# The end of a fused Mamba-2 and MXFP4 kernel: last block's reload, gate and quantiser rearranged

### What is the reference?

```python
x = L0_attn_u                                  # (2, 4096, 256) f32
# layer 1: pre-norm, Mamba-2 (SSD), 32 heads of 8, 64 states
xBCzA = layernorm(x) @ W_in.T                  # x, B, C, z, A of every token
xBC = causal_conv4(xBC) + conv_b
dt = softplus(A_log)
Y_diag = einsum(C, B, exp(segsum(-dt)), x)     # inside a chunk
states = scan over chunks
Y_off = einsum(C, states, exp(cumsum(-dt)))    # from the chunks before
y = Y_diag + Y_off + D * x
x = x + (y * silu(z + z_bias)) @ W_out.T
# layer 2: pre-norm, linear with MXFP4 fake quantisation
h = layernorm(x)
# per 32 values: e = floor(log2(max|h|)); scale = 2**(e-2) * 2**(0.5*tanh(4*delta))
# q = round(clip(h/scale, -6, 6)) to the FP4 grid; h_q = scale * q
x = x + h_q @ w_q.T + bias
```

### Which lines change?

For the last block alone:

- The reload is issued in two parts, `load_last(0)` for channels 0 to 127 (with `ECS` and the residual `UC`) from slot 12 of the last block, and `load_last(1)` for channels 128 to 255 after the last store. The gate still waits for both.
- The gate's four steps (`e_gate`) and the quantiser's three GpSimd steps (`e_quantised`) run on VectorE.
- The second half gets a bank (`psT`) and a buffer (`MM`) of its own, and its projection no longer waits for the first half's residual sum.
- TensorE computes the last pair's outputs in front of the transposes of block 14's second half.

```diff
...
         QE = sb("QE", [P, 3, 2 * NQB])
         XQ = sb("XQ", [P, 2 * D], BF16)
         XQT = sb("XQT", [P, 2 * KT, P], BF16)
+        QXE = [QX[:, :], MM[:, :]]
         POW = sb("POW", [P, NSUB])
         SPARE = sb("SPARE", [P, 1])

...
         psY = ps[2][:, 1, 4 * Q:7 * Q]
         psT = ps[3][:, 0, :]
         psG = ps[3][:, 1, :]
+        psE = [psG, psT]
         psN3 = psN.rearrange("n (a c) -> n a c", c=CS)
         psW = [ps[2][:, 0, :], ps[2][:, 1, :], psT]
         psGb = psG.bitcast(BF16)[:, 0:512]
+        psEb = [psGb, psT.bitcast(BF16)[:, 0:512]]
+
+        def bank(b, i):
+            return i if b == NBLK - 1 else 0

         ld_const, ld_fb, ld_rc = sem("ld_const"), sem("ld_fb"), sem("ld_rc")
         ld_sel, ld_o, ld_f = sem("ld_sel"), sem("ld_o"), sem("ld_f")
...
                                     "bits0 clamp0 up0 q0 amax1 expo1 step1 inv1 fac1 "
                                     "out0 bits1 clamp1 up1 q1 out1", lead=1)
         q_pool = Steps(sem("q_pool"), "xs0 clip0 xq0 xs1 clip1 xq1", lead=1)
+        e_dve = Steps(sem("e_dve"), "yo0 yd0 yx0 gate0 yo1 yd1 yx1 gate1 xs0 clip0 xq0 "
+                                    "xs1 clip1 bits1 clamp1 up1 q1 xq1 out1")
         c_act = Steps(sem("c_act"), "xqt0 xqt1", lead=1)
         n_act = Steps(sem("n_act"), "norm0 norm1", lead=1)
         c_pe = Steps(sem("c_pe"), "wot0 wot1 xqt0 ffn0 xqt1 ffn1", lead=1)
...
         blk = ctx.enter_context(nc.Block())
         N_CONST, N_SEL, N_O, N_CX, N_CW = 6, 2 * NSUB, 3, 4, 4
         N_RC = 8
+
+        def y_loaded(b):
+
+            return ((b + 1) * Y_DMAS + (2 if b == NBLK - 1 else 0)) * 16

         def at(i):
             return bass.ds(i, 1)
...
                 sync.wait_ge(c_dve.sem, c_dve.after("res1", b - 1))
                 sync.dma_start(UC, u_v[b]).then_inc(ld_uc, 16)

+            def load_last(ct):
+
+                b = NBLK - 1
+                for e in range(2):
+                    sync.wait_ge(st_y[e].sem, st_y[e].done((b * (NP // 2) + (NP // 2 if ct else 5)) * YST_DMAS))
+                if ct == 0:
+                    sync.wait_ge(c_pe.sem, c_pe.after("wot1", b - 1))
+                    sync.wait_ge(a_pool.sem, a_pool.after("gz", b))
+                    for k in range(2):
+                        heads = ecs_d[b][k * (NH // 2):(k + 1) * (NH // 2)].unsqueeze(1)
+                        sync.dma_start(ECS[:, k, :], heads.broadcast_to([NH // 2, HD, T])).then_inc(ld_y, 16)
+                for half in range(2):
+                    cols = slice(half * HT, (half + 1) * HT)
+                    pairs = yo_d[b].rearrange("j (s r) t -> s j r t", s=NSUB)[:, ct * (NP // 2):(ct + 1) * (NP // 2)]
+                    for s in range(2):
+                        sync.dma_start(YO[half][:, ct, s * P:(s + 1) * P],
+                                       pairs[half * 2 + s, :, 0:16, :]).then_inc(ld_y, 16)
+                    sync.dma_start(YD[half][:, ct, :], yd_d[b][ct * P:(ct + 1) * P, cols]).then_inc(ld_y, 16)
+                if ct == 0:
+                    sync.wait_ge(c_dve.sem, c_dve.after("res1", b - 1))
+                    sync.dma_start(UC, u_v[b]).then_inc(ld_uc, 16)
+
             def store_c(b, half):
-                sync.wait_ge(c_dve.sem, c_dve.after(f"out{half}", b))
+                if b == NBLK - 1 and half:
+                    sync.wait_ge(e_dve.sem, e_dve.after("out1", 0))
+                else:
+                    sync.wait_ge(c_dve.sem, c_dve.after(f"out{half}", b))
                 sync.dma_start(out_v[b][half], XR[half].rearrange("p (s d) -> p s d", s=2)).then_inc(st_out[half].sem, 16)

             def body(b, p, a=True, c=True, tail=True, ln=True):
...
                         store_c(b - 2, 0)
                     if v == 6 and a:
                         store_sums(b + 1)
+                    if v == 12 and not a:
+                        load_last(0)
                     if v == 9 and tail:
                         store_c(b - 2, 1)
                     if v == 9 and not c:
...
             run_blocks(sync, body)
             store_y(NBLK - 1, NP - 2, NG - 2)
             store_y(NBLK - 1, NP - 1, NG - 1)
-            load_c(NBLK - 1)
+            load_last(1)
             store_c(NBLK - 2, 0)
             store_c(NBLK - 2, 1)
             store_c(NBLK - 1, 0)
...
                 dve.wait_ge(ld_uc, (b + 1) * 16)
                 dve.wait_ge(st_out[i].sem, st_out[i].done(b))
                 dve.wait_ge(c_pe.sem, c_pe.after(f"wot{i}", b))
-                v_.tensor_tensor(XR[i], psG, UC[:, 2 * i:2 * i + 2, :].rearrange("p s d -> p (s d)"), ALU.add
+                v_.tensor_tensor(XR[i], psE[bank(b, i)], UC[:, 2 * i:2 * i + 2, :].rearrange("p s d -> p (s d)"), ALU.add
                                  ).then_inc(c_dve.sem, 1)

             def c_stats(b, i):
...

             def c_out(b, i):
                 dve.wait_ge(c_pe.sem, c_pe.after(f"ffn{i}", b))
-                v_.tensor_tensor(XR[i], psG, XR[i], ALU.add).then_inc(c_dve.sem, 1)
+                v_.tensor_tensor(XR[i], psE[bank(b, i)], XR[i], ALU.add).then_inc(
+                    e_dve.sem if bank(b, i) else c_dve.sem, 1)
+
+            def e_then(ins, name):
+                ins.then_inc(e_dve.sem, 1)
+                dve.wait_ge(e_dve.sem, e_dve.after(name, 0))
+
+            def e_gate(b, p, i):
+
+                cols = slice(i * HT, (i + 1) * HT)
+                dve.wait_ge(ld_y, y_loaded(b))
+                e_then(v_.tensor_tensor(YO[i], YO[i], ECS[:, :, cols], ALU.mult), f"yo{i}")
+                e_then(v_.tensor_tensor(YO[i], YO[i], YD[i], ALU.add), f"yd{i}")
+                dve.wait_ge(h_pool.sem, h_pool.after("xs", b))
+                e_then(v_.tensor_tensor(YO[i], YO[i], XC[p][:, :, cols], ALU.add), f"yx{i}")
+                dve.wait_ge(a_pool.sem, a_pool.after("gz", b))
+                v_.tensor_tensor(YO[i], YO[i], GZ[p][:, :, cols], ALU.mult).then_inc(e_dve.sem, 1)
+
+            def e_quantised(b, i):
+                x = QXE[i]
+                dve.wait_ge(n_act.sem, n_act.after(f"norm{i}", b))
+                exponents(c_then(b), str(i), x)
+                c_then(b)(v_.tensor_scalar(q_inv, q_inv, FS[:, 2, 2 * NQB:2 * NQB + 1], None, ALU.mult), f"fac{i}")
+                e_then(v_.tensor_tensor(split(x), split(x), q_inv.unsqueeze(2).broadcast_to([P, 2 * NQB, QB]), ALU.mult),
+                       f"xs{i}")
+                e_then(v_.tensor_scalar(x, x, 6.0, -6.0, ALU.min, ALU.max), f"clip{i}")
+                then = e_then if i else c_then(b)
+                then(v_.tensor_scalar(QM[:, :].bitcast(I32), x.bitcast(I32), EXPONENT, None, ALU.bitwise_and), f"bits{i}")
+                round_clamp(then, str(i))
+                then(v_.scalar_tensor_tensor(x, QM[:, :], MAGIC, x, ALU.mult, ALU.add), f"up{i}")
+                then(v_.scalar_tensor_tensor(x, QM[:, :], -MAGIC, x, ALU.mult, ALU.add), f"q{i}")
+                dve.wait_ge(c_pe.sem, c_pe.after("xqt0", b) if i else c_pe.after("xqt1", b - 1))
+                v_.tensor_tensor(split(XQ[:, :]), split(x), q_step.unsqueeze(2).broadcast_to([P, 2 * NQB, QB]), ALU.mult
+                                 ).then_inc(e_dve.sem, 1)

             def o_then(ins, name):
                 ins.then_inc(o_dve.sem, 1)
...
             round_down(c_then(NBLK - 2), "1")
             c_out(NBLK - 2, 1)
             t = NBLK - 1
+            e_gate(t, 1, 0)
+            e_gate(t, 1, 1)
             c_res(t, 0)
             c_stats(t, 0)
             c_sums(t, 0)
             c_res(t, 1)
             c_stats(t, 1)
             c_sums(t, 1)
-            c_exponents(t, 0)
-            c_binade(t, 0)
-            round_up(c_then(t), "0")
-            round_down(c_then(t), "0")
-            c_exponents(t, 1)
+            e_quantised(t, 0)
+            e_quantised(t, 1)
             c_out(t, 0)
-            c_binade(t, 1)
-            round_up(c_then(t), "1")
-            round_down(c_then(t), "1")
             c_out(t, 1)

         @blk.gpsimd
...
             def c_step(b, name, p, i):
                 cols = slice(i * HT, (i + 1) * HT)
                 if name == "yo":
-                    pool.wait_ge(ld_y, (b + 1) * (Y_DMAS * 16))
+                    pool.wait_ge(ld_y, y_loaded(b))
                     ins = g_.tensor_tensor(YO[i], YO[i], ECS[:, :, cols], ALU.mult)
                 elif name == "yd":
                     pool.wait_ge(c_pool.sem, c_pool.after(f"yo{i}", b))
...
             run_blocks(pool, body)
             q_clip(NBLK - 2, 1)
             q_times(NBLK - 2, 1)
-            for i in range(2):
-                for name in ("yo", "yd", "yx", "gate"):
-                    c_step(NBLK - 1, name, 1, i)
+            pool.sem_inc(c_pool.sem, 8)
             for i in range(2):
                 c_root(NBLK - 1, i)
-            for i in range(2):
-                q_scale(NBLK - 1, i)
-                q_clip(NBLK - 1, i)
-                q_times(NBLK - 1, i)

         @blk.scalar
         def _(act):
...
```

(40 more changed lines are left out.)

### What did one profiled run look like?

How to read it: one execution, slowest core, us unless ns; L and a number is a source line. 1 busy time by engine, 2 the same in 40 slices (tenths; PEclk the granted TensorE clock), 3 DMA queues, 4 the chain that set the end, 5 groups by cost and what they waited for, 6 DMA issues and landing times.

```text
span 1935.4 us, 83266 instructions
## 1 busy us (share of the span) xinstructions
PE 1687.5 (87%) x36194; PEld 1340.3 (69%) x36194; DVE 1438.1 (74%) x2623; ACT 1334.3 (69%) x2398; POOL 1217.2 (63%) x1208
## 2 busy tenths in 40 slices
PE   3888989999898999989899998989999898999872
PEld 2666767777676777767677776767777676777751
DVE  4776778786777878778787877878787787878662
ACT  5765777676767767677776767777676777767540
POOL 2454666757666675866667576666758666665643
PEclk8898999999999999999999999999999999999985
DMA  6000202121020211202021120202012020212101
GB/s 155 22 22 14 81 17 80 27 60 47 22 78 22 80 26 49 58 22 77 22 81 27 46 60 20 79 22 81 26 47 61 21 78 22 70 27 64 28 21 59
DMA packets 174052, 92.98 MB, mean 48 GB/s; under 512 B 78585, under 2 KB 169466, under 8 KB 173690
## 3 DMA queue, kind: packets, MB, share of 16 engines
q1 hardware_dynamic: 172420, 87.28, 16.3%
q10 hardware_dynamic: 1270, 0.38, 0.1%
HBM read 51.43 MB, written 36.18 MB: 45 GB/s over the span
## 4 chain that ended last, share of the span: by engine, by line
PE 36%; DVE 23%; ACT 19%; POOL 8%; issue 8%; DMA 4%; SPq 2%; ACTq 0%; DVEq 0%; POOLq 0%
PE ps L1398 19%; DVE TAP L507 5%; DVE BC L504 5%; ACT TAP L1095 5%; ACT BC L1087 4%; DVE MM L526 4%; PE ps L1381 4%; POOL BC L817 3%; PE ps L1452 3%; DMA yo_d<-YSB 3%; ACT LM L1105 3%; PE ps L1430 2%; PE ps L1518 2%; PE ps L1441 2%; PE ps L1468 2%
## 5 line engine op out<-in xcount | busy, mean ns | idle before, releaser
L817 POOL TENSOR_TENSOR BC<-BC,TAP 128x512 f32<-128x512 f32 x512 | 663.5, 1296 | 532.6 <-DVE TAP L507 528.1
L1398 PE MATMUL ps<-UT,WALL 128*128 128x260 f16 x6912 | 868.0, 275 | 90.9 <-DVE TAP L507 88.5
L1398 PEld LDWEIGHTS ps<-UT,WALL 128*128 128x128 f16 x6912 | 641.2, 98 | 230.3 <-DVE TAP L507 115.2
L1087 ACT ACTIVATE BC<-ps,PAR 128x512 f32<-128x512 f32 x512 | 397.9, 777 | 416.0 <-PE ps L1398 414.5
L504 DVE SCALAR_TENSOR_TENSOR BC<-ps,PAR,BC 128x512 f32<-128x512 f32 x512 | 381.6, 745 | 113.3 <-ACT TAP L1095 110.7
L507 DVE SCALAR_TENSOR_TENSOR TAP<-ps,PAR,TAP 128x512 f32<-128x512 f32 x544 | 403.5, 742 | 0.0
L1095 ACT ACTIVATE TAP<-ps,PAR 128x512 f32<-128x512 f32 x544 | 369.7, 680 | 0.2 <-POOL BC L817 0.2
L515 DVE TENSOR_TENSOR_SCAN SCR<-D,ps 128x144 f32<-128x144 f32 x256 | 115.8, 452 | 188.6 <-PE ps L1430 187.4
L526 DVE TENSOR_TENSOR MM<-ps,LM 128x512 f32<-128x512 f32 x256 | 176.6, 690 | 83.6 <-ACT LM L1105 83.5
L1452 PEld LDWEIGHTS ps<-BC 64*64 64x64 f32 x8192 | 144.7, 135 | 82.1 <-POOL BC L817 58.1
L1452 PE MATMUL ps<-BC 64*64 64x64 f32 x8192 | 179.3, 225 | 24.6 <-ACT YSB L1111 14.3
(11 more groups left out here) (152 smaller groups left out, 1932.9 us busy)
## 6 DMA issues: line engine op xcount, KB each, us to landing
yo_d<-YSB SPq DMA_DIRECT2D x256, 64.0 KB
LNU<-in_L_attn_u SPq DMA_DIRECT2D x16, 512.0 KB, 6.7
yd_d<-YSB SPq DMA_DIRECT2D x256, 32.0 KB
EU<-ecs_d SPq DMA_DIRECT2D x32, 256.0 KB
YDO<-yo_d SPq DMA_DIRECT2D x128, 64.0 KB
YDO<-yd_d SPq DMA_DIRECT2D x32, 256.0 KB
EU<-in_L_attn_u SPq DMA_DIRECT2D x16, 512.0 KB
out<-XRB SPq DMA_DIRECT2D x32, 256.0 KB, 2.2
```

The costliest lines, as they stand in the source:

```text
L817: g_.tensor_tensor(dst, dst, TAP[tile][:, :], ALU.add).then_inc(f_pool.sem, 1)
L1087: a_.activation(halves(dst), tap(src, 3), ACT.Identity, bias=par[:, 4:5], scale=par[:, 3:4]).then_inc(f_act.sem, 1)
L1398: i = mm(dst, w[:, k, wp, :], utp[:, k, up, cols], start=n == 0, stop=n == KT * len(PARTS) - 1, skip_group_check=quadrant)
```

### What were the times without the change?

| what | value |
|---|---|
| time, median of 3 (range) | 1936.96 us (1933.9 to 1942.21) |
| profiled execution's own time | 1937.22 us |
| its span | 1935.4 us |
| busy PE / DVE / ACT / POOL | 87% / 74% / 69% / 63% of the span |
| gate of the last block on GpSimd | 1895.17 to 1905.95 us |
| first, second projection of the last block on PE | 1900.72 us, 3.37 us; 1906.10 us, 2.94 us |
| last sum on VectorE | 1932.09 us, 0.69 us |

### What was expected?

The prediction took one serial chain to bound the last 55 us; reload, gate, projections and quantiser shorten the span by about 16.8 us, less 1 us for extra loads, giving 1921 us, range 1916 to 1928.

### Faster or slower?

Faster: a run takes 1.1% less time than it did.

| what | before | changed |
|---|---|---|
| time, median of 6 runs (range) | 1939.51 us (1933.9 to 1942.53) | 1917.97 us (1914.7 to 1920.92) |
| ratio, 95% interval | | 0.9891 (0.9873 to 0.9909) |
| span of the profiled execution | 1935.4 us | 1917.7 us |
| its own time | 1937.22 us | 1919.5 us |
| mean granted clock of TensorE in it | 0.972 | 0.978 |

The ratio is a gain of 21.1 us (17.6 to 24.6); the two profiled executions differ by 17.7 us in their spans. The time lies inside the range that was forecast. The experiments with a ratio were timed against the kernel before again, 1938.82 us (median of 12); the two without one are single executions.

A forecast was written before the change was run, and what follows sets the result against it.

The forecast's parts named there:

- Outputs ahead of the transposes: Start of the reload: the outputs' copy starts near 1878 us and not at 1881.95, 4 us gained.
- Half of the loads moved into the last block: Reload: six of twelve load issues of 0.59 us drop out, 3.5 us; the gate starts near 1887.3 us.
- Gate and projections: After the reload: four steps save 2.3 us, the second projection follows the first directly; quantiser begins near 1898.6, not 1910.84.
- Quantiser: Last block: two halves of about 5.9 us on VectorE, without GpSimd hand-overs, end near 1910.3 us against 1927.07.
- The loads in the last block: Last block: 1 us taken off the gain for the extra loads moved there.
- the worst case: Last block's thirteenth slot: nine issues and 1.25 MB delay row loads and stores some 6 us in three slots; 1939 us.

### Why was the prediction right?

**The cause.** The last block's end is one serial chain with little beside it, so what leaves the chain leaves the time. From the end of the last masked scores to the end of the kernel it took 58.67 us before and 41.21 us after; these 17.46 us are the shortening of the profiled span (1935.4 to 1917.7 us) but for 0.2 us. The forecast had 16.8 us for it. Half of the gain, 8.7 us, is the reload of the last outputs, from 18.4 to 9.7 us; the gate with its projections gave 4.1 us and the quantiser 4.6 us. With the new reload alone, put into the kernel before, the time fell by 8.9 us (ratio 0.9954, 0.9939 to 0.9969); with everything but the new reload it fell by 8.3 us (0.9957, 0.9940 to 0.9975). In the profiles of these two the tail fell by 8.1 and 8.0 us, together 1.4 us less than by the whole change: 0.9 us of a load that landed later in the one and 0.8 us of a slower second projection in the other, less some tenths the other way. Within this the parts add up.

**Outputs ahead of the transposes, forecast 4 us.** 3.9 us: their copy came 1.3 us behind the masked scores and not 5.2 us. Before, these matmuls stood in TensorE's order behind a transpose whose input came from a chain through VectorE and GpSimd; TensorE waited 4.96 us for that input. Put ahead of it, they ran 0.14 us behind the masked scores.

**Half of the loads moved into the last block, forecast 3.5 us of issues and a landing of 2 to 3.7 us.** From the outputs' copy to the gate it took 8.4 us and not 13.2 us, 4.8 us less: six issues fewer are 3.7 us of it, and a last load that landed in 2.6 us and not in 3.7 us the rest. The gate started at 1886.2 us, forecast 1887.3. VectorE, which has the gate now, was free only 0.64 us earlier; a still faster reload would have met that limit.

**Gate and projections, forecast 1898.6 us for the quantiser's start.** It was 1897.8, 11.6 us behind the gate's start where the forecast has 11.3. The sum was right, the shares that it names were not: it counts 2.3 us for VectorE's faster steps (0.69 us against 1.26 us) and leaves the rest to a second bank, which lets the second projection follow the first. With the gate back on GpSimd and the second bank kept, the second projection started 10.9 us behind the gate's start, exactly as before: its input was that late, later than the sum for which the bank had made it wait. The bank brings nothing without the faster gate. On VectorE the gate's second half was ready 5.65 us behind the gate's start and not 10.78 us, and this, not four steps' 2.3 us, is what lets the second projection come early. What the bank then adds was not run; an estimate from the changed kernel's rows is about 1.2 us at most, since the first sum ended at 1893.81 us and the second projection had begun at 1892.6.

**Quantiser, forecast two halves of 5.9 us.** They took 11.65 us together. The forecast named slow steps and hand-overs of GpSimd as what goes. They took 16.23 us before. With scale, clip and last product back on GpSimd and all else kept they took 14.10 us, so GpSimd was 2.45 us of the gain; the other 2.13 us were waits of the second half, about 1.1 us for the one buffer and 1.1 us behind the first half's sum. On VectorE the products with a broadcast scale took 0.69 us against 1.05 us on GpSimd, and the clip 0.43 us against 0.61 us. The Trainium skill ("GPSIMD Engine Reference", 4.1 Engine selection) calls GpSimd about half as fast on elementwise operations of two inputs and "roughly line-rate" on those of one. The traces agree for the gate (1.26 against 0.69 us); the products with a broadcast scale cost 1.5 times as much and the clip, of one input, 1.4 times.

**The loads in the last block, forecast 1 us of loss and, at worst, 1939 us.** No loss shows in the masked scores: from the sixth last to the last it took 35.2 to 36.0 us in four kernels with the extra loads, and 36.3 and 35.6 us in two without them, one execution each. The delay that the worst case rests on did occur, some 6 us in each of three slots by the forecast. In the changed kernel the queue of SyncE issued the group (1.5 MB by the profile's sizes, 1.25 in the forecast) from 1841.1 to 1847.7 us without a break:

```profile
...
1845.97 1.71 SPq L391 DMA_DIRECT2D EU<-in_L_attn_u  x1
1847.72 0.62 SPq L341 DMA_DIRECT2D yd_d<-YSB  x1
...
1850.13 0.63 SPq L341 DMA_DIRECT2D yd_d<-YSB  x1
...
1855.53 0.58 SPq L341 DMA_DIRECT2D yd_d<-YSB  x1
...
```

Outputs copied by 1843.48 us were stored only from 1847.72, 4.2 us later, where the kernel before stored the same outputs at once; the next ones were 1.9 us late, and the third, copied by 1855.50, went out at once. So the queue had caught up by the third store, and the masked scores show no delay.

**What stays open.** The timed comparison gives 21.1 us (17.6 to 24.6), the tail 17.5 us, just below that interval; the forecast's own gain, 15.8 us from 1936.96 us, is 5 us short of it. The two profiled executions don't lie at the medians: the one before, 1937.22 us, is 2.3 us below its median, and the changed one, 1919.5 us, 1.5 us above, which is the whole difference between their 17.7 us and the 21.5 us between the medians. Executions of one kernel scatter by more (1933.9 to 1942.5 us before, 1914.7 to 1920.9 us after), and in six profiled executions of six kernels the last masked scores ended anywhere from 1876.3 to 1879.9 us, without regard to the change. No run settles whether the rest is more than such scatter. Gate and quantiser were each put back in one execution only, so their shares rest on the rows of the profiles and not on times.

### What carries over to other kernels?

Look at the end of a kernel as a stage of its own: code laid out for overlap with a next block keeps its orders and its shared buffers there, where each becomes a wait in full. Ask of each step on the last chain what it really needs (these outputs needed no transpose, half of the loads behind the last store needed no last store), and move the rest ahead of it. Before two parts of a change are summed, ask which wait ends last once only one of them is made: here the bank without the faster gate bought nothing. A load moved ahead delays what stands behind it in its queue, and is free only where nothing waits for that (here a store went out 4.2 us late, and the last masked scores show no delay).

### What did the runs show of the hardware?

In this tail TensorE mostly ran at half its clock. The windows of the changed kernel (stretch, its length, busy us of PE, of its weight loads, of DVE, ACT and POOL, each with its number of instructions, granted clock of TensorE, DMA share, GB/s):

```profile
...
1876.00:1880.00 4.00, 1.06 (x32) 0.87 (x33) 2.64 (x5) 0.33 (x1) 1.05 (x1) 0.50 0.09 24
...
1889.00:1892.60 3.60, 3.36 (x8) 2.76 (x9) 2.77 (x5) 0.00 (x0) 0.00 (x0) 0.50 0.00 0
1892.60:1896.00 3.40, 3.36 (x9) 2.33 (x8) 1.69 (x5) 0.00 (x0) 0.88 (x3) 0.59 0.00 0
1896.00:1903.00 7.00, 0.00 (x0) 0.00 (x0) 6.45 (x17) 2.18 (x4) 1.84 (x6) 0.70 0.00 0
1903.00:1909.00 6.00, 4.08 (x18) 2.01 (x18) 5.62 (x13) 0.60 (x1) 0.00 (x0) 0.50 0.00 0
...
```

Six matmuls of the linear took 1.46 us here (granted clock 0.50, which is 1.2 GHz) and 0.83 us inside the last block at 1864.99 us (granted clock 1.00, which is 2.4 GHz). The clock was at 0.50 until 1895 us, rose at the end of 6.7 us of projections (0.81 on average from 1895 to 1896), stood at 1.00 from 1896 to 1898, when TensorE had nothing to do, and was 0.50 again from 1899 on and for the linear. The Trainium skill ("TensorE: Matmul & The Clock Gate", Part 1, What's actually happening) says that throttled is the default and recent activity releases it. This rise behind work and fall behind idleness agree with it; not all work was followed by a rise, since 4.08 us of matmuls between 1880 and 1885 us left the clock at 0.50.

The same projections met the rise at different points. In the changed kernel the two came together and took 6.74 us. With the reload undone the same sixteen matmuls, also in one piece, took 5.4 us, the second half of them at 1.00:

```profile
...
1902.00:1905.80 3.80, 3.52 (x9) 2.90 (x10) 2.81 (x5) 0.00 (x0) 0.00 (x0) 0.52 0.00 0
1905.80:1908.00 2.20, 1.82 (x9) 1.26 (x7) 1.90 (x6) 0.00 (x0) 0.12 (x1) 1.00 0.00 0
...
```

With the gate on GpSimd the second projection came after a gap, found the clock at 1.00 and took 1.97 us; with the new reload alone it came after a gap too, found 0.50 and took 3.75 us. So the same projections can differ by more than 1 us through the clock alone, in kernels whose work in the tail is nearly the same, and such a difference must be looked for before a step of the tail is judged by one profile. It does not always reach the time: from the gate's start to the quantiser's start it took 11.56 us with the 6.74 us of projections and 11.42 us with the 5.4 us, since in the latter the first half's norm, which needs only the first projection, ended last.
